# Maxima units of an attention stage regrouped: 13 ahead of the first scores, 25 in the first third of each image

## What was changed

Thirteen units stand before image 0 where there were 22, and image 0 makes units 13 to 21 by its step 5. Every image makes its last 25 units between its first steps and step 20, and 22 units of the next one from step 21 on (from step 25 in image 2). Eight operations of the router's norms for images 0 and 1 go into image 2, the rest is placed anew in image 3, and several waits of the shared PSUM place follow the new order. In the first join, the subtraction reads its bf16 operand through a copy in PSUM.

```diff
@@ -1173,6 +1173,7 @@
...
         first_turn = pair[1][:, 1, :]
+        high_part = pair[1][0:TB, 1, 400:400 + TQ * NH].rearrange("p (t h) -> p t h", h=NH)
@@ -1185,6 +1186,7 @@
...
         mscored, reduced, joined = P.sem("att_mscored"), P.sem("att_reduced"), P.sem("att_joined")
+        high_copied = P.sem("att_high_copied")
         hi, lo, nm_turned, nm_copied = (P.sem(f"att_{x}") for x in ("hi", "lo", "nm_turned", "nm_copied"))
@@ -1220,21 +1222,23 @@
...
-        EARLY = 36
-        BEGUN = [DONE[1]] + [EARLY] * (BO - 2) + [NU]
-        FIRST_DONE = 18
+        BEFORE = 13
+        BEGUN = [BEFORE] + [DONE[1]] * (BO - 1)
+        SECOND_DONE, THIRD_DONE, AHEAD = 5, 20, 21
+        AHEAD_LATE = 25
         TURN_BEHIND, COPY_BEHIND = 3, 2
...
-        TAIL_WORK = {0: [("sq6", 0), ("sq6", 1)], 1: [("var6", 0)], 2: [("rs6", 0)], 3: [("norm6", 0), ("var6", 1)],
-                     4: [("rs6", 1)], 5: [("norm6", 1), ("logits", 0), ("logits", 1)],
-                     6: [("residual", 0), ("logits", 2), ("logits", 3), ("sq6", 2)], 7: [("choose", 0)],
-                     8: [("soft", 0)], 9: [("choose", 1), ("choose", 2), ("residual", 1)], 10: [("choose", 3), ("choose", 4)],
-                     11: [("choose", 5), ("choose", 6), ("choose", 7)], 12: [("choose", 8), ("choose", 9), ("choose", 10)],
-                     13: [("choose", 11), ("choose", 12)], 14: [("we", 0)], 15: [("we", 1)], 16: [("var6", 2)],
-                     17: [("rs6", 2)]}
+        TAIL_WORK = {BO - 2: {1: [("sq6", 0)], 5: [("sq6", 1)], 6: [("var6", 0), ("rs6", 0)],
+                              7: [("norm6", 0), ("var6", 1), ("rs6", 1)], 9: [("norm6", 1)]},
+                     BO - 1: {5: [("residual", 0), ("sq6", 2)], 6: [("logits", 0), ("logits", 1)],
+                              7: [("logits", 2), ("logits", 3), ("choose", 0)], 8: [("soft", 0), ("residual", 1)],
+                              9: [("var6", 2), ("choose", 1)], 10: [("rs6", 2), ("choose", 2), ("choose", 3)],
+                              11: [("choose", 4), ("choose", 5), ("norm6", 2)], 12: [("choose", 6), ("choose", 7), ("choose", 8)],
+                              13: [("choose", 9), ("choose", 10), ("choose", 11)], 14: [("choose", 12)],
+                              15: [("we", 0)], 16: [("we", 1)]}}
@@ -1244,11 +1248,13 @@
...
             ALL, TURN = 3 * NPC, 4
-            if i == 0:
-                due = [1 + n * FIRST_DONE // len(own) for n in range(len(own))]
-                due += [FIRST_DONE + 1 + n * (ALL - 1 - FIRST_DONE) // len(ahead) for n in range(len(ahead))]
-            else:
-                due = [n * ALL // len(own + ahead) for n in range(len(own + ahead))]
+            second = [e for e in own if e[1] < DONE[1]]
+            due = [1 + n * (SECOND_DONE - 1) // len(second) for n in range(len(second))]
+            first = SECOND_DONE if second else 1
+            third = len(own) - len(second)
+            due += [first + n * (THIRD_DONE - first) // third for n in range(third)]
+            start = AHEAD_LATE if i == BO - 2 else AHEAD
+            due += [start + n * (ALL - start) // len(ahead) for n in range(len(ahead))]
             tops = {}
@@ -1266,9 +1272,9 @@
...
                         out.append(("o", q - 1))
-                out += TAIL_WORK.get(p, []) if last else []
+                out += TAIL_WORK.get(i, {}).get(p, [])
             if last:
-                out += [("w", NPC - 1), ("d", NTC - 1), ("r", NTC - 1), ("norm6", 2)]
+                out += [("w", NPC - 1), ("d", NTC - 1), ("r", NTC - 1)]
             return out
@@ -1286,18 +1292,20 @@
...
             pe.wait_ge(squared6, x + 1)
-            if 1 <= x < BO - 1:
+            if x == 0:
+                pe.wait_ge(reduced, NU * (BO - 1))
+            elif x < RT:
                 pe.wait_ge(ln6_done, x)
-            if x == RT:
-                pe.wait_ge(we_ready, RT)
+            elif x == RT:
+                pe.wait_ge(e_ready, RT)
             mm2(nc, place, cst["average"], sq4[x % 2]).then_inc(var6_ready, 1)
...
             pe.wait_ge(f_normed, x + 1)
-            if x < RT:
-                pe.wait_ge(ln6_done, RT)
+            if at == 0 and x < RT:
+                pe.wait_ge(reduced, NU * BO)
             for b, t in enumerate(RSTART):
@@ -1307,7 +1315,7 @@
...
             if x == 0:
-                pe.wait_ge(e_ready, RT)
+                pe.wait_ge(ln6_done, RT + 1)
             else:
@@ -1696,6 +1704,8 @@
...
                 slot = places[(NU * x + n) % len(places)]
+                if x == BO - 1 and n == 0:
+                    pe.wait_ge(ln6_done, RT)
                 if x or n >= len(places):
@@ -1723,18 +1733,16 @@
...
                 pe.wait_ge(stacks_in[0], S_IN)
-                for n in range(DONE[1]):
+                for n in range(BEFORE):
                     top_unit(n, 0, 0, first_mp)
...
                         turn(first_turn, 0, 0)
-                pe.wait_ge(nm_copied, 1)
-                turn(first_turn, 0, 1)
...
                     if n < 2:
-                        pe.wait_ge(reduced, DONE[1])
+                        pe.wait_ge(reduced, BEFORE)
                         return
@@ -1783,7 +1791,7 @@
...
                 if i == 0:
-                    pe.wait_ge(nm_copied, 2)
+                    pe.wait_ge(nm_copied, 1)
                     pe.wait_ge(v_ready, BO)
@@ -1888,7 +1896,10 @@
...
                 nc.vector.tensor_copy(nm[:, :, 0, :], nmh[:]).then_inc(hi, 1)
-                nc.vector.scalar_tensor_tensor(nm[:, :, 1, :], mT, -1.0, nmh[:], ALU.mult, ALU.subtract)\
+                if e == 0:
+                    nc.vector.tensor_copy(high_part, nmh[:]).then_inc(high_copied, 1)
+                    dve.wait_ge(high_copied, 1)
+                nc.vector.scalar_tensor_tensor(nm[:, :, 1, :], mT, -1.0, nmh[:] if e else high_part, ALU.mult, ALU.subtract)\
                     .then_inc(lo, 1)
@@ -1900,14 +1911,12 @@
...
             def before():
-                for n in range(DONE[1]):
+                for n in range(BEFORE):
                     reduce(n, 0, first_mp)
...
                         copy_turned(first_turn, 0, 0)
-                join(0, 1)
-                copy_turned(first_turn, 0, 1)
...
                 n = BASE[i]

```

## The computation

```python
h = _rmsnorm(x, ln1_w)
...
scores = jnp.einsum('bhtd,bhsd->bhts', q, k) / jnp.sqrt(jnp.float32(HD))
scores = jnp.where(causal[None, None], scores, jnp.float32(-1e+30))
att = jax.nn.softmax(scores, axis=-1)
y = jnp.einsum('bhts,bhsd->bhtd', att, v).transpose(0, 2, 1, 3).reshape(Bx, Tx, Cx)
x = x + y @ wo.T
flat = _rmsnorm(x, ln2_w).reshape(-1, Cx)
probs = jax.nn.softmax(flat @ router_w.T, axis=-1)
tp, ti = jax.lax.top_k(probs, TOPK)
...
for e in range(NE):
    hh = jax.nn.silu(flat @ w1[e].T) * (flat @ w3[e].T)
    out = out + weights[:, e:e + 1] * (hh @ w2[e].T)
return x + out.reshape(Bx, Tx, Cx)
```

## Baseline

| | |
|---|---|
| measured time, median of 3 | 750.16 us (748.39 to 751.36) |
| profiled execution, its own time | 749.95 us |
| span of its slowest core | 747.7 us |
| TensorE busy in the span | 680.9 us (91%) |
| VectorE busy | 518.2 us (69%) |
| ScalarE busy | 382.1 us (51%) |
| maxima, VectorE | 188 reductions, 108.4 us, mean 606 ns |
| maxima, TensorE matmuls | 240, 79.0 us |

### One profiled run, no edit

How to read it: one execution, slowest core, us unless ns; L and a number is a source line. 1 busy time by engine, 2 the same in 40 slices (tenths; PEclk the granted TensorE clock), 3 DMA queues, 4 the chain that set the end, 5 groups by cost and what they waited for, 6 DMA issues and landing times. The chain is left out here.

```text
span 747.7 us, 19527 instructions; the slowest of 8 cores (741.5 to 747.8 us)
## 1 busy us (share of the span) xinstructions
PE 680.9 (91%) x8180; PEld 370.7 (50%) x8180; DVE 518.2 (69%) x1015; ACT 382.1 (51%) x666; POOL 153.3 (20%) x138
## 2 busy tenths in 40 slices
PE   6989988999999999897779998999898899999997
PEld 4654333446665565554444454454443354555553
DVE  2478786758836557657896887888746578677665
ACT  2555334147779876577633454544465463333332
POOL 1001456692000000235171112111123100000000
PEclk9999998999999999999556999999989899999999
DMA  6450000000036850142660302100000000000000
GB/s 146 132 134 10 2 2 1 1 2 3 2 74 174 115 104 15 50 138 58 130 126 1 65 2 49 18 1 1 1 2 1 2 2 2 16 3 16 2 17 15
DMA packets 17606, 30.59 MB, mean 41 GB/s; under 512 B 5804, under 2 KB 7982, under 8 KB 17136
## 3 DMA queue, kind: packets, MB, share of 16 engines
q1 hardware_dynamic: 16944, 28.30, 17.5%
q10 hardware_dynamic: 576, 1.05, 0.4%
HBM read 24.67 MB, written 3.55 MB: 38 GB/s over the span
## 5 line engine op out<-in xcount | busy, mean ns | idle before, releaser
L1869 DVE TENSOR_REDUCE mx<-pair 114x1 f32<-114x456 f32 (+3 forms) x188 | 108.4, 606 | 25.5 <-PE pair L1708 12.4
L1850 ACT ACTIVATE prob<-pair 128x684 f32<-128x684 f32 (+5 forms) x144 | 82.2, 596 | 85.1 <-PE pair L1759 60.2
L850 ACT ACTIVATE gelu_out<-pair,b 128x514 f32<-128x514 f32 x128 | 84.6, 690 | 48.8 <-PE pair L681 48.8
L2150 ACT ACTIVATE ex_sl<-pair 128x514 f32<-128x514 f32 x88 | 52.7, 599 | 93.2 <-PE pair L2052 88.4
L2200 DVE TENSOR_TENSOR ex_hu<-ex_sl,pair 128x514 f32<-128x514 f32 x88 | 60.8, 691 | 38.7 <-PE pair L2052 36.4
L1705 PE MATMUL pair<-k_stack,q_stack 96*114 96x456 bf16 (+3 forms) x240 | 79.0, 365 | 7.6 <-DVE mx L1869 6.9
L681 PE MATMUL pair<-XN,w 64*64 64x257 f32 x1024 | 81.0, 385 | 0.5 <-ACT gelu_out L850 0.5
L2052 PE MATMUL pair<-HN,ex_w 64*64 64x257 f32 x896 | 71.2, 391 | 0.9 <-ACT ex_sl L2150 0.4
L1756 PE MATMUL pair<-q_stack,k_stack 98*128 98x342 bf16 (+8 forms) x288 | 62.0, 288 | 7.7 <-DVE XO L1414 3.1
L697 PE MATMUL pair<-gelu_out,w2c 64*64 64x257 f32 x896 | 68.2, 383 | 0.1
L2093 PE MATMUL pair<-ex_hu,ex_w 64*64 64x257 f32 x704 | 54.2, 379 | 4.0 <-DVE we L1389 3.4
(11 more groups left out here) (271 smaller groups left out, 1254.1 us busy)
## 6 DMA issues: line engine op xcount, KB each, us to landing
gelu_out<-in_patches SPq DMA_DIRECT2D x15, 393.5 KB
XO<-sel_rows SPq DMA_DIRECT2D x40, 128.5 KB, 4.0
silu_sel_hid<-sel_rows SPq DMA_DIRECT2D x24, 128.5 KB, 4.2
q_stack<-parts_d SPq DMA_DIRECT2D x24, 128.5 KB, 5.4
parts_d<-part SPq DMA_DIRECT2D x12, 192.8 KB, 6.2
ex_w<-in_ex_w SPq DMA_DIRECT2D x2, 704.0 KB, 7.2
XN<-XN SPq DMA_DIRECT2D x8, 128.5 KB, 2.3
out<-ex_out ACTq DMA_DIRECT2D x4, 257.0 KB, 2.6
```

The source lines that it names most:

```text
L850: nc.scalar.activation(gelu_out[:, x % 2, m, q, :, :], S[(4 * x + k) % 2][:, :, 0:CH], ACT.Gelu_apprx_tanh, bias=b1[:, m:m + 1]).then_inc( ...
L1850: nc.scalar.activation(prob[(u // 2) % 3][0:m, 2 * kv:2 * kv + 2, 0:w], ps[n % 2][0:m, :, 0:w], ACT.Exp, scale=0.25).then_inc(expd, 1)
L1869: nc.vector.tensor_reduce(out, places[(NU * x + n) % len(places)][0:TB, 0:nh * w].rearrange("p (h n) -> p h n", h=nh), axis=AX.X, op=ALU.m ...
L2150: nc.scalar.activation(sl[n % 2][:], place("g", n)[:, :, 0:CH], ACT.Silu).then_inc(silu_done, 1)
```

## Forecast, written ahead of the run

TensorE was taken to bound the attention stage. Gains of 9.3 us, less about 2 us for block 1 and about 0.7 us in each of images 1 and 2, gave net 6 us: 744 us, range 738 to 751.

## On the chip

Change in run time: +1.7%.

The changed kernel takes 764.63 us (median), the kernel before 750.05 us: 1.017 times as long, 95% interval 1.0148 to 1.0193. It is slower by 1.7%, where 744 us was forecast. The profiled execution took 765.72 us, its slowest core spans 762.4 us against 747.7 us.

What follows compares the result with a forecast made beforehand.

Steps and rivals of the forecast that it cites:

- The wait of 1.57 us ahead of image 3 goes: At the boundary ahead of image 3: TensorE's 1.57 us wait disappears, as block 0 is turned earlier than that boundary.
- TensorE's work stays the same, only idle time or clock can be won: Attention stage, 376 to 586 us: all 188 maxima units remain; denser work may end half-rate clock earlier, counted as nothing.
- Scores begin near 385 us: Ahead of image 0: with 13 units, scores begin about 8 us earlier than 392.92 us, beside the last 9 units.
- Thirteen units ahead, 5 us of idle time kept: Start of image 0: of about 8 us, 5 us gain kept, as 9 units inside image 0 take VectorE 4.9 us.
- Block 1 of image 0 costs about 2 us: Image 0, turned at step 8, scored at step 9: TensorE stands through a 0.50 us copy and a transfer, about 2 us.
- The bf16 operand alone holds the join for 1.80 us: Join behind the 22 units ahead of image 0, running to 391.30 us: its bf16 operand alone holds it 1.80 us.
- The last norm leaves the chain, 0.7 us: Ahead of the expert stage, where TensorE idles 1.90 us: the last norm leaves VectorE's chain, gaining 0.7 us.
- VectorE has room in image 3, 2 us: Image 3: units moved there from images 0 and 2 use VectorE, busy 3.90 and 4.83 of 10 us; gain 2 us.
- The way to the other side that was named (dense first thirds, a late router chain): Every image: TensorE waits 3 us on maxima; router chain reaches experts 2 us late; then 754 us. Chance of slower 0.10.
- the 0.7 us put down for each of images 1 and 2: First steps of images 1 and 2: 25 units ask VectorE for 15 us in some 18 us; cost about 0.7 us each.

## Looking back

### Why the prediction was wrong

The kernel was forecast at 744 us and took 764.63 us. The main cause is the turn of each image's second block of maxima, which the new order puts in the last step of the image ahead, right behind the join that feeds it. TensorE then waits 1.14 us at each of the three boundaries, and on most cores the granted clock goes from 2.4 to 1.2 GHz behind it. With the units of the next image done six steps sooner, one line of the change, the kernel took 752.23 us: some 12 of the 14 us lost were gone; the line moves these units along with the turns. The second cause is the early start. With 22 units ahead of image 0 again and all else as changed, the kernel took 755.48 us: the 13 units, forecast to win 5 us and to cost 2, lost 9.1 us.

- **"The wait of 1.57 us ahead of image 3 goes": wrong, and the step that failed most.** The prediction looked at the turn of the first block, which does lie earlier, and not at the turn of the second one. It was one wait in the kernel before, because only there a join stood in the last step. Now units 0 to 21 of every next image are spread to the last steps, so three waits of 1.14 us stand there. When they were moved, TensorE's waits ahead of the turned blocks on core 5, those for ScalarE among them, fell from 5.8 to 0.7 us, while waits for VectorE's outputs and copies grew by 2.7 us. That is 2.4 us; the clock, below, is 5.8 us; where the other 4 us or so came from was not separated.
- **"TensorE's work stays the same, only idle time or clock can be won": right, but the clock was then put at nothing in the sum.** On core 5 the clock is at half rate for some 6.8 us behind each boundary (0.66, 0.68 and 0.66 in the windows from 450, 500 and 550 us). With eight idle-filling matmuls in each wait of 1.14 us, and the turns no sooner, these stretches disappeared on all eight cores and the kernel took 758.78 us, 5.8 us less. The page "TensorE: Matmul & The Clock Gate" of the Trainium skill, section "HAM oscillation — how this bites in real kernels", tells of a kernel whose waits between bursts of matmuls throw the engine back to half rate, and charges such a stretch with half its length. By that page's rule the three stretches are an estimate of 10.2 us on the slowest core; the filled run measured 5.8 us. The trace agrees with the rule's direction, though the waits here are shorter than those the page tells of, and the measured number is the smaller one. On cores 2, 6 and 7 only one or two of the three stretches were there: the spans of these three fell by 2.6 us on average between the two profiles, those of the other five by 7.8 us.
- **"Scores begin near 385 us": wrong by 7 us.** They began at 392.27 us against 392.92. The sum took a transfer of 2 us for the second block and none for the first one. The maxima of the first block were copied at 383.75 us, and their transfer stood in one queue behind nine loads and three stores, the last of which waited until 386.23 us for GpSimd; TensorE stood 8.65 us. Put ahead of the last store and the loads, it made TensorE stand only 2.72 us, but the first exponential then waited for the last store, until 391.98 us on core 1, and came no sooner behind the first unit than in the changed kernel (15.3 to 18.3 us over the cores, against 14.8 to 17.6). The kernel took 761.71 us, a gain of 2.9 us that its interval does not make certain. So the 8 us were not had in any run.
- **"Thirteen units ahead, 5 us of idle time kept": wrong.** All in all, 13 units ahead in place of 22 cost 6.5 us in the kernel before (756.87 against 750.40 us), 9.1 us in the changed one (764.63 against 755.48) and 6.0 us where the boundaries were mended (752.23 against 746.23). The first exponential did come some 4 us sooner behind the first unit (14.8 to 17.6 us over the cores, against 19.1 to 20.8), so the loss lies behind it: on core 5 image 0 took 60.12 us from its first score, in place of 52.93.
- **"Block 1 of image 0 costs about 2 us": right**, 2.54 us measured. It brought a second cost that was not in the sum: half rate at some time between 402 and 418 us on every core, where the kernel before was back at full rate by 398 to 407 us. How much of the loss that is was not tried.
- **"The bf16 operand alone holds the join for 1.80 us": not borne out.** The same subtraction with the same operand in SBUF took 0.16 us in the changed kernel, where it comes while GpSimd stands still.
- **"The last norm leaves the chain, 0.7 us": about right.** The wait ahead of the experts went from 1.90 to 1.29 us.
- **"VectorE has room in image 3, 2 us": not shown.** With 22 units ahead of image 0 and the turns off the boundary, the regrouped kernel took 746.23 us, 4.0 us under the kernel before. But that holds the 0.6 us of the last norm, the wait of 1.57 us ahead of image 3 that is gone, and a half-rate stretch of 6.8 us behind it, which the kernel before had on all eight cores and this one on none. No run separates what the room in image 3 gave.
- **The way to the other side that was named (dense first thirds, a late router chain) was not the one.** TensorE's waits on the maxima were 5.5 us, 6.8 before, so the 0.7 us put down for each of images 1 and 2 do not show either. TensorE did wait 1.4 us for VectorE's last copy of image 3, beside the router's last operations, but this stayed so in the run of 746.23 us.

### What to carry to other kernels

When an order of work is packed anew, look at the last step of each group: an operation that needs the one right ahead of it turns into a wait there, and on TensorE a wait of about 1 us can cost more in half-rate clock than in itself (here three waits of 1.14 us, and 5.8 us of clock). To see whether a gap costs clock or time, fill it with matmuls that nobody reads; the wait stays, and what the kernel gains is the clock's part. Compare the clock with the kernel before as well: a stretch that was there already is no part of the loss. Before a start is moved forward, list everything that it waits for, the queue ahead of its transfer and the first wait of each engine behind it included; the latest of them is all that can be won.

### What the runs showed of the hardware that was not expected

- A gap of 1.14 us in TensorE was followed by some 6.8 us at 1.2 GHz on five of the eight cores at all three boundaries; on the other three cores the same gap was at one or two of them followed by none. In the same kernel with the gap filled, none of the eight cores showed one.
- On core 5, in the first join, the subtraction took 0.74 us in the kernel before, with its bf16 operand in SBUF, and 0.17 us when that was read from a copy in PSUM (the copy took 0.16 us); GpSimd was busy both times. The second join took 1.80 us for it in the kernel before with GpSimd busy, and 0.16 us in the changed kernel, where it comes at 401.74 us and GpSimd stands still. With 22 units ahead again and GpSimd busy, it took 1.15 us on core 4. No run changed this alone.
- A transfer of 2.7 KB that lands 1.62 us after its issue when the queue is empty took over 4 us from the end of its issue behind nine loads and three stores of 64 to 193 KB.
